# Projecting keys, values and queries of a Perceiver attention in three rounded passes over split operands

**Profiler page.** The page is one execution under the profiler, slowest core; times in us unless marked ns, Lnnn a source line. Parts: engine busy times, 40 slices in busy tenths (PEclk is TensorE's granted clock), DMA queues, the critical chain, the costliest instruction groups (busy, mean ns, idle before and its releaser), DMA issues.

```text
span 978.1 us, 13155 instructions
## 1 busy us (share of the span) xinstructions
PE 803.9 (82%) x4114; PEld 560.1 (57%) x4114; DVE 701.0 (72%) x1885; ACT 449.2 (46%) x896; POOL 316.5 (32%) x343
## 2 busy tenths in 40 slices
PE   4999999799979996869995878999966517999990
PEld 2654674277427643747773455667654516888870
DVE  5689877987797678564554745667687977777776
ACT  2377356535643574333332335353622305676760
POOL 2000010020002002275553583333341455676740
PEclk9899999999999999788997889999997657999995
DMA  7000000000000000427994710000000412564718
GB/s 257 22 1 22 22 1 22 22 22 1 22 1 1 10 13 0 172 120 219 297 251 108 246 54 12 1 21 2 22 1 0 167 49 60 185 225 161 250 59 268
DMA packets 47795, 82.89 MB, mean 85 GB/s; under 512 B 5648, under 2 KB 36368, under 8 KB 47472
## 3 DMA queue, kind: packets, MB, share of 16 engines
q1 hardware_dynamic: 39664, 60.15, 18.0%
q0 software_dynamic: 7632, 20.85, 7.4%
q10 hardware_dynamic: 432, 1.05, 0.3%
HBM read 60.14 MB, written 21.89 MB: 84 GB/s over the span
## 4 chain that ended last, share of the span: by engine, by line
PE 45%; DVE 31%; ACT 9%; issue 5%; POOL 4%; DMA 4%; DVEq 0%; SPq 0%; ACTq 0%; POOLq 0%
DVE psums L1750 6%; PE ring_psum L569 4%; PE ring_psum L554 4%; PE acc_psum L613 3%; PE ring_psum L601 3%; PE ring_psum L784 2%; PE ring_psum L846 2%; PE ring_psum L865 2%; PE ring_psum L796 2%; PE acc_psum L784 2%; ACT probs L1328 2%; PE ring_psum L984 2%; PE ring_psum L1006 2%; PE ring_psum L640 2%; DMA xg<-l_rows,source 1%
## 5 line engine op out<-in xcount | busy, mean ns | idle before, releaser
L1750 DVE TENSOR_TENSOR psums<-psums,probs 128x1024 f32<-128x1024 f32 x88 | 107.7, 1224 | 23.6 <-ACT probs L1328 15.0
L1328 ACT ACTIVATE probs<-ring_psum,mbias,rkey 128x512 f32<-128x512 f32 x128 | 89.2, 781 | 26.3 <-PE ring_psum L601 19.5
L613 PE MATMUL acc_psum<-probs,vals 128*64 128x512 f32 x384 | 93.8, 610 | 0.0
L1160 POOL TENSOR_SCALAR rowhot<-iota,rrow 128x128 f16<-128x128 f32 x24 | 14.0, 604 | 190.8 <-DVE rtile L1828 130.4
L1256 POOL DMA_INDIRECT y_choices<-y,y_to x40 | 42.8, 1070 | 46.2 <-DVE y L2293 37.0
L1184 POOL DMA_INDIRECT xg<-h_rows,source x47 | 44.5, 947 | 37.1 <-PE ring_psum L776 33.2
L601 PE MATMUL ring_psum<-qhi,khi 64*128 64x512 f32 x192 | 44.7, 455 | 12.7 <-ACT probs L1328 5.1
L1328 ACT ACTIVATE probs<-ring_psum,lbias,rkey 128x512 f32<-128x512 f32 x64 | 44.8, 780 | 17.3 <-PE ring_psum L601 14.4
L1243 POOL DMA_INDIRECT xg<-l_rows,source x40 | 47.5, 1187 | 14.9 <-issue 9.1
L984 PE MATMUL ring_psum<-eT_parts,w_parts 128*128 128x320 f32 x288 | 48.5, 323 | 3.6 <-issue 2.3
L846 PE MATMUL ring_psum<-ctx_t,uT 128*128 128x512 f32 x100 | 48.5, 623 | 2.8 <-ACT uT L1418 1.6
(11 more groups left out here) (396 smaller groups left out, 2053.4 us busy)
## 6 DMA issues: line engine op xcount, KB each, us to landing
w<-in_w SPq DMA_DIRECT2D x32, 512.0 KB, 7.3
y_rows<-ysb SPq DMA_DIRECT2D x47, 128.0 KB, 3.9
ctx_in<-in_ctx SPq DMA_DIRECT2D x8, 512.0 KB, 3.9
e_gu<-in_e_gu SPq DMA_DIRECT2D x1, 4096.0 KB, 13.8
ctx_t<-in_ctxT SPq DMA_DIRECT2D x8, 512.0 KB, 5.4
ctx_n<-in_ctx SPq DMA_DIRECT2D x8, 512.0 KB, 5.7
y_choices<-zeros SPq DMA_DIRECT2D x1, 4096.0 KB, 15.7
y_both<-y_choices SPq DMA_DIRECT2D x16, 256.0 KB, 5.9
```

The source lines that it names most:

```text
L613: last = pe.matmul(acc_psum[h * DH0:(h + 1) * DH0, m % 2, :], vals[:, j, (2 * p + h) * DH0:(2 * p + h + 1) * DH0], probs[:, n % NPROB, h, ...
L1328: act.activation(probs[:, n % NPROB, h, :], ring.bank(key), ACT.Exp, bias=lbias[:, :] if j < TB else mbias[:, b, j - TB:j - TB + 1], scale ...
L1750: dve.tensor_tensor(dst, dst, src, ALU.add).then_inc(psums_added, 1)
```

**Timings so far.**

- time before, median of 3 runs: 974.25 us (973.56 to 977.5)
- profiled execution, its own time: 979.82 us
- its span in the profile: 978.1 us
- granted TensorE clock, mean of the span: 0.913 of full
- TensorE busy: 803.9 us (82%)
- VectorE busy: 701.0 us (72%)
- ScalarE busy: 449.2 us (46%)
- GpSimd busy: 316.5 us (32%)
- chain that ended last, by engine: PE 45%, DVE 31%, ACT 9%

**Task.**

```python
# x: (4, 512, 256) latents, ctx: (4, 1024, 256), 4 heads of 64
xn = layernorm(ctx, ln_x_g, ln_x_b)
ln = layernorm(x, ln_l_g, ln_l_b)
q = ln @ W_q                                               # 256 x 256
kv = jnp.concatenate([xn @ W_kv, ln @ W_kv], axis=1)       # 256 x 512
k, v = (kv[..., :256], kv[..., 256:])
qn = rmsnorm(q, q_gamma) * SCALE                           # per head
kn = rmsnorm(k, k_gamma)
sim = jnp.einsum('bhid,bhjd->bhij', qn, kn)                # 512 x 1536 per head
attn = jax.nn.softmax(where(mask, sim, -big), axis=-1)
out = jnp.einsum('bhij,bhjd->bhid', attn, v)
x = x + out @ W_out + b_out
...
```

**Change tried.** The weights are split once into a high part (rounded to F32R by ScalarE) and a low part (the rest, by GpSimd). ScalarE now moves both banks of a turned group, rounded, to xhi. VectorE makes the rest for both banks in two instructions each: first bank times gain minus xhi into rden, then plus bias into xlo. Each f32 product becomes three in F32R: xhi with the high weights, xhi with the low ones, xlo with the high ones. Both banks of a turned group are released by VectorE's first instruction.

```diff
@@ buffers
-        xnT = place(at, "xnT", [P, 2, KC, S])
+        xhi = place(at, "xhi", [P, 2, KC, S], F32R)
+        xlo = place(at, "xlo", [P, 2, KC, S], F32R)
...
@@ TensorE
             def project_keys(g):
-                for k in range(KC):
-                    ring.wait_evacuated(pe, ("xT", g, k))
+                pe.wait_ge(x_high, KC * (g + 1))
                 for p in range(NPAIR):
                     bank = ring.take(pe, ("kT", g, p))
+                    cols_of = slice(p * P, (p + 1) * P)
                     for k in range(KC):
-                        last = pe.matmul(bank, wkv[:, k, p * P:(p + 1) * P], xnT[:, g % 2, k, :],
-                                         start=(k == 0), stop=(k == KC - 1))
+                        for part in range(2):
+                            pe.matmul(bank, wkv_parts[:, part, k, cols_of], xhi[:, g % 2, k, :], start=(k == 0 and part == 0), stop=False)
+                    if p == 0:
+                        pe.wait_ge(x_low, KC * (g + 1))
+                    for k in range(KC):
+                        last = pe.matmul(bank, wkv_parts[:, 0, k, cols_of], xlo[:, g % 2, k, :], start=False, stop=(k == KC - 1))
                     last.then_inc(unit_done, 1)
...
             def token_major(key, g, i, w):
                 bank = ring.take(pe, key)
                 for t in range(2):
+                    rows_of = slice((2 * i + t) * P, (2 * i + t + 1) * P)
+                    dst = bank[:, t * D:(t + 1) * D]
                     for k in range(KC):
-                        last = pe.matmul(bank[:, t * D:(t + 1) * D],
-                                         xnT[:, g % 2, k, (2 * i + t) * P:(2 * i + t + 1) * P], w[:, k, :],
-                                         start=(k == 0), stop=(k == KC - 1))
+                        for part in range(2):
+                            pe.matmul(dst, xhi[:, g % 2, k, rows_of], w[:, part, k, :], start=(k == 0 and part == 0), stop=False)
+                        last = pe.matmul(dst, xlo[:, g % 2, k, rows_of], w[:, 0, k, :], start=False, stop=(k == KC - 1))
                 last.then_inc(unit_done, 1)
...
@@ GpSimd, once, ahead of its first work on the rows
+            for i, (parts, full) in enumerate(weight_parts):
+                pool.wait_ge(w_high, i + 1)
+                pool.tensor_tensor(parts[:, 1, :, :], full[:, :, :], parts[:, 0, :, :].bitcast(F32), ALU.subtract).then_inc(w_low, 1)
...
@@ ScalarE
+            act.wait_ge(wkv_loaded, 16)
+            for i in range(2):
+                act.activation(wkv_parts[:, 0, :, i * D:(i + 1) * D], wkv[:, :, i * D:(i + 1) * D], ACT.Copy).then_inc(w_high, 1)
+            act.wait_ge(wq_loaded, 16)
+            act.activation(wq_parts[:, 0, :, :], wq[:, :, :], ACT.Copy).then_inc(w_high, 1)
...
             def evac_turned(g):
-                ring.wait_done(act, ("xT", g, 1))
...
-                act.activation(xnT[:, g % 2, 1, :], ring.bank(("xT", g, 1)), ACT.Identity, bias=col(n + "_b1"),
-                               scale=col(n + "_g1")).then_inc(ring.evacuated(("xT", g, 1)), 1)
+                for k in range(KC):
+                    ring.wait_done(act, ("xT", g, k))
+                    act.activation(xhi[:, g % 2, k, :], ring.bank(("xT", g, k)), ACT.Identity, bias=col(f"{n}_b{k}"),
+                                   scale=col(f"{n}_g{k}")).then_inc(x_high, 1)
...
@@ VectorE
             def evac_turned(g):
...
-                dve.tensor_scalar(xnT[:, g % 2, 0, :], ring.bank(key), col(n + "_g0"), col(n + "_b0"),
-                                  ALU.mult, ALU.add).then_inc(ring.evacuated(key), 1)
+                if g >= 4:
+                    dve.wait_ge(attn_evacuated, NPAIR * ((g - 1) // 3))
+                for k in range(KC):
+                    key = ("xT", g, k)
+                    dve.wait_ge(x_high, KC * g + k + 1)
+                    if g or k:
+                        dve.wait_ge(x_low, KC * g + k)
+                    dve.scalar_tensor_tensor(rden[:, :], ring.bank(key), col(f"{n}_g{k}"), xhi[:, g % 2, k, :].bitcast(F32),
+                                             ALU.mult, ALU.subtract).then_inc(ring.evacuated(key), 1)
+                    ring.wait_evacuated(dve, key)
+                    dve.tensor_scalar(xlo[:, g % 2, k, :], rden[:, :], col(f"{n}_b{k}"), None, ALU.add).then_inc(x_low, 1)
```

More of the change, by code:

```diff
@@ L205, in build @@
         phase_at = at[0]
-        wq = place(at, "wq", [P, KC, D])
-        wkv = place(at, "wkv", [P, KC, 2 * D])
+        wq_parts = place(at, "wq_parts", [P, 2, KC, D], F32R)
+        wkv_parts = place(at, "wkv_parts", [P, 2, KC, 2 * D], F32R)
         wout = place(at, "wout", [P, KC, D])
         xn = place(at, "xn", [P, 2, TB, D])
-        xnT = place(at, "xnT", [P, 2, KC, S])
+        xhi = place(at, "xhi", [P, 2, KC, S], F32R)
+        xlo = place(at, "xlo", [P, 2, KC, S], F32R)
         khi = place(at, "khi", [P, NPAIR, KT0 * P], F32R)
@@ L228, in build @@
         probs = place(at, "probs", [P, NPROB, 2, S])
+        wkv = nc.alloc_sbuf_tensor_at("wkv", [P, KC, 2 * D], F32, offset=probs_at)
+        wq = nc.alloc_sbuf_tensor_at("wq", [P, KC, D], F32, offset=probs_at + KC * 2 * D * 4)
         qsq = nc.alloc_sbuf_tensor_at("qsq", [P, TB, D], F32, offset=probs_at + (NPROB - 1) * 2 * S * 4)
@@ L314, in build @@
         small_loaded = sem("small_loaded")
-        wa_loaded = sem("wa_loaded")
+        wkv_loaded = sem("wkv_loaded")
+        wq_loaded = sem("wq_loaded")
+        wout_loaded = sem("wout_loaded")
+        w_high = sem("w_high")
+        w_low = sem("w_low")
+        x_high = sem("x_high")
+        x_low = sem("x_low")
         wb_loaded = sem("wb_loaded")
@@ L560, in project_rows @@
                     for i in range(2):
-                        token_major(("q", g, i), g, i, wq[:, :, :])
+                        token_major(("q", g, i), g, i, wq_parts)
                 for i in range(2):
-                    token_major(("v", g, i), g, i, wkv[:, :, D:2 * D])
+                    token_major(("v", g, i), g, i, wkv_parts[:, :, :, D:2 * D])
             def token_major(key, g, i, w):
@@ L702, in _ @@
             transposes(0)
-            pe.wait_ge(wa_loaded, 48)
+            pe.wait_ge(w_high, 1)
+            pe.wait_ge(w_low, 1)
             for b in range(B):
@@ L708, in _ @@
                     transposes(g + 1)
+                    pe.wait_ge(w_high, 3)
+                    pe.wait_ge(w_low, 3)
+                    pe.wait_ge(wout_loaded, 16)
                 project_rows(g)
@@ L1161, in row_onehots @@
                 last.then_inc(rowhot_ready, 1)
+            weight_parts = [(wkv_parts[:, :, :, 0:D], wkv[:, :, 0:D]), (wkv_parts[:, :, :, D:2 * D], wkv[:, :, D:2 * D]), (wq_parts, wq)]
+            for i, (parts, full) in enumerate(weight_parts):
+                pool.wait_ge(w_high, i + 1)
+                pool.tensor_tensor(parts[:, 1, :, :], full[:, :, :], parts[:, 0, :, :].bitcast(F32), ALU.subtract).then_inc(w_low, 1)
             add_bias(0)
@@ L1260, in _ @@
         def _(act):
-            act.dma_start(wkv[:, :, :], a["wkv"]).then_inc(wa_loaded, 16)
+            act.dma_start(wkv[:, :, :], a["wkv"]).then_inc(wkv_loaded, 16)
             act.wait_ge(zero_made, 1)
             act.activation(act_warm[:, :], zero16[:, :], ACT.Exp)
-            act.dma_start(wq[:, :, :], a["wq"]).then_inc(wa_loaded, 16)
-            act.dma_start(wout[:, :, :], a["wout"]).then_inc(wa_loaded, 16)
+            act.dma_start(wq[:, :, :], a["wq"]).then_inc(wq_loaded, 16)
+            act.dma_start(wout[:, :, :], a["wout"]).then_inc(wout_loaded, 16)
+            act.wait_ge(wkv_loaded, 16)
[3 more added lines that the diff above has]
+            act.activation(wq_parts[:, 0, :, :], wq[:, :, :], ACT.Copy).then_inc(w_high, 1)
             act.wait_ge(small_loaded, 48)
             def evac_turned(g):
-                ring.wait_done(act, ("xT", g, 1))
                 n = "ln_l" if g % 3 == 0 else "ln_x"
@@ L1690, in evac_turned @@
             def evac_turned(g):
-                key = ("xT", g, 0)
-                ring.wait_done(dve, key)
                 n = "ln_l" if g % 3 == 0 else "ln_x"
@@ L1753, in normalize_attention @@
                 key, m = ("den", b, p), b * NPAIR + p
+                dve.wait_ge(x_low, KC * (min(3 * b + 3, NG - 1) + 1))
                 ring.wait_done(dve, key)
```

**Effect.** Run time went up by 0.75%.

| | before | after |
|---|---|---|
| median, us | 974.25 | 981.9 |
| lowest and highest, us | 973.56, 977.5 | 980.13, 984.7 |
| ratio to before, 95% interval | | 1.0075 [1.0049, 1.0101] |
| profiled execution: its own time, its span, us | 979.82, 978.1 | 982.92, 981.2 |
| granted TensorE clock | 0.913 | 0.903 |

The change costs 7.65 us; by the interval of the ratio it can be 4.8 to 9.8. Five runs of each kernel stand behind the medians. The profiled execution of before lies 5.6 us above its median, so the two traces differ by only 3.1 us: they are read here for the place, and the timed ratios for the size.

The account below looks back on a forecast made before the run. Between batches TensorE sets the pace until the queries are turned, then VectorE until the exponentials' sums. Three batch changes, each 1 us gained to 0.5 lost, and 1.5 us lost in batch 0 sum to about zero: 973.5 us, range 966 to 981.

Parts of the forecast that it names:

- in batch 0 VectorE runs without slack through the first groups: 1.5 us lost: First groups of batch 0: VectorE has no idle time to hide its added work, so 1.5 us are lost.
- The split weights fall into idle time: Splitting the weights into high and low parts, like ScalarE's extra moves, was claimed to fall into idle time.
- 1 us gained to 0.5 lost: Each of three batch changes: TensorE's savings against waits and VectorE's additions, net 1 us gained to 0.5 lost.
- Two waits: Batch changes: output projection waits for VectorE; TensorE waits for the next group's normalized rows, which come 1 us later.
- About 0.75 us less for each of 28 sets: TensorE's products: rounded passes take some 0.75 us less for each of 28 sets, about 20 us of TensorE.
- 1.8 us more per group: VectorE's 0.80 us move becomes two subtractions and two additions, 2.6 us: 1.8 us more per group, 22 us over twelve.
- The strongest way to slower: VectorE sets the chain throughout, 22 us, 996 us: Whole kernel: VectorE sets the chain throughout, all 22 us show, 996 us; chance of slower 0.20.

**Why the prediction was wrong.**

The prediction was "no difference", 973.5 us with a range of 966 to 981; measured were 981.9 us, 0.75% slower.

**Main cause.** VectorE's added work. In the three-pass kernel VectorE makes the low half of the turned rows with two subtractions and two additions per group; giving VectorE its single move back, with all three passes kept, brought the time from a ratio of 1.0075 to 0.997 of the kernel before, about 10 us. The traces of single executions show where (us; f32 products means that VectorE's added work is kept):

| stretch | before | changed | single move back | f32 products |
|---|---|---|---|---|
| start to first sum of exponentials | 59.19 | 64.28 | 59.11 | 66.86 |
| attention of batch 0 | 46.56 | 48.18 | 49.20 | 46.01 |
| between batches, three together | 110.57 | 108.33 | 103.05 | 114.51 |
| attention of batches 1 to 3 | 172.15 | 171.01 | 172.52 | 171.41 |
| sum | 388.47 | 391.80 | 383.88 | 398.79 |

From the third column to the second, VectorE's work costs 5.2 us at the start and 5.3 between the batches, and the attention gives 2.5 back: 7.9 us in all. From the first to the third, the rounded products save 7.5 us between the batches and nothing at the start, and the attention of batch 0 loses 2.6. So between the batches the saving covers VectorE's work. Ahead of the first sum it does not: beside VectorE's added work the rounded products give 2.6 us there (64.28 for 66.86). With the single move back for the first four of twelve groups alone, the first sum started at 59.02 us and the time was 1.0006 of before: 6.8 us of the 10 by the ratios, but only 3.7 of the 7.9 by the traces. The share of the start in the whole loss is therefore not settled more closely than that.

**The step that failed: "in batch 0 VectorE runs without slack through the first groups: 1.5 us lost".** The mechanism was named, the size was off by more than three times: the first sum of exponentials starts at 64.28 us instead of 59.19, 5.1 us later. VectorE before and after at the start, after with one instruction of GpSimd:

```profile
24.67 1.40 DVE L1665 BATCH_NORM_STATS2 st<-ctx_in 128x6 f32<-128x256 f32 x4
...
44.52 1.41 DVE L1733 SCALAR_TENSOR_TENSOR qlo<-ring_psum,gqk,qhi 128x512 fp32r<-128x512 f32 x2 [2.85 <-ACT qhi L1316]
...
56.08 0.81 DVE L1696 TENSOR_SCALAR xnT<-ring_psum,cols 128x512 f32<-128x512 f32 x1
...
59.19 0.69 DVE L1748 COPY psums<-probs 128x1024 f32<-128x1024 f32 x1
```

```profile
8.37 1.27 POOL L1185 TENSOR_TENSOR wq_parts<-wq,wq_parts 128x512 fp32r<-128x512 f32 x1
8.47 1.18 DVE L1672 TENSOR_SCALAR nwt<-nwt 128x4 int32<-128x4 int32 x1
...
17.68 1.40 DVE L1694 BATCH_NORM_STATS2 st<-ctx_in 128x6 f32<-128x256 f32 x4
...
29.31 1.40 DVE L1694 BATCH_NORM_STATS2 st<-ctx_in 128x6 f32<-128x256 f32 x4
...
47.73 1.41 DVE L1769 SCALAR_TENSOR_TENSOR qlo<-ring_psum,gqk,qhi 128x512 fp32r<-128x512 f32 x2 [2.27 <-ACT qhi L1345]
...
59.32 0.75 DVE L1730 SCALAR_TENSOR_TENSOR rden<-ring_psum,cols,xhi 128x512 f32<-128x512 f32 x1
...
64.28 0.69 DVE L1784 COPY psums<-probs 128x1024 f32<-128x1024 f32 x1
```

Read down the two fences: the statistics of group 2 are 4.6 us late, mainly after two groups' low halves and a stall at 8.47 us (next); the stretch with the rounded products of group 1 gets 1.4 back, so the low queries are 3.2 us late; the low half of group 3 then stands right ahead of the first sum and adds 1.9. By the forecast's own 1.8 us per group, the four groups moved ahead of the first sum add 7.2 us; it charged 1.5 and did not say what would hide the rest. The rounded products hid 2.6: with f32 products and VectorE's work kept, the first sum comes at 66.86 us, 7.7 later than before. No more was to be had from them there: with VectorE's single move back, it comes at 59.11 us, no earlier than in the kernel before.

**"The split weights fall into idle time".** A term put at nothing. VectorE's instruction at 8.47 us took 1.0 us longer than its usual 0.17 and ended with GpSimd's splitting of the query weights (8.37 to 9.64 us). With the single move back a stall of 1.35 us stood at the same place, and VectorE was 1.3 us late at the statistics of group 2; at the low queries it had made that up.

**The attention of batch 0.** The forecast had no loss there; it took 1.6 us longer. It was long with VectorE's single move back too (49.20 us), and not with f32 products (46.01), so this comes with the rounded products. TensorE's granted clock was 0.50 at the first scores (last section).

**"1 us gained to 0.5 lost" at each batch change.** Measured in the two traces: 0.9 lost, 0.35 gained, 2.8 gained. The first is worse than the forecast, the second within it, the third better: no next batch follows there, so VectorE makes two groups' low halves in it and not three (argued from its list, not tested). Two waits came as forecast: between batches 0 and 1 the output projection waited 0.56 us for VectorE, and TensorE 1.14 us for the next normalized rows. Together the three changes gained 2.2 us, so the loss does not lie in this step.

**"About 0.75 us less for each of 28 sets".** 0.6 us, so 17 us instead of 20. Only a part reaches the end: with f32 products put back and VectorE's work kept, the kernel took 1.0118 of before, so the saving is worth 4 us there by the ratios and 7 by the traces; with VectorE's single move it is worth 2.9 and 4.6. The rest becomes waiting and a slower TensorE. The groups of the trace (busy, mean ns, idle before and its releaser) show it, TensorE before, then after:

```profile
L601 PE MATMUL ring_psum<-qhi,khi 64*128 64x512 f32 x192 | 44.7, 455 | 12.7 <-ACT probs L1328 5.1 <-DVE rden L1756 4.7 <-DVE xnT L1696 2.6
...
L540 PE MATMUL ring_psum<-ident,xn 128*128 128x128 f32 x96 | 15.3, 312 | 13.7 <-DVE xn L1686 13.7
```

```profile
L616 PE MATMUL ring_psum<-qhi,khi 64*128 64x512 f32 x192 | 46.8, 479 | 15.1 <-DVE rden L1730 5.9 <-ACT probs L1357 4.7 <-DVE rden L1793 3.3
...
L549 PE MATMUL ring_psum<-ident,xn 128*128 128x128 f32 x96 | 16.6, 329 | 22.1 <-DVE xn L1715 22.1
```

TensorE's wait for normalized rows grew from 13.7 to 22.1 us, and its wait ahead of these scores from 12.7 to 15.1, in which that for VectorE's move out of a bank went from 2.6 to 5.9: 10.8 us more in these two groups. And TensorE was busy only 8.0 us less, not 17. In the first layer its mean granted clock was 0.94 instead of 0.97; clock times busy time (0.97 of 344.5 us before, 0.94 of 336.4 after) is 18 us less, an estimate from these figures that fits the 17.

**"1.8 us more per group".** Two groups of three cost about that (two at 0.75 and two at 0.49, for 0.80: 1.7 us). But once per batch the first addition takes 1.47 to 1.53 us, as GpSimd scales the queries at that moment; the forecast had no such term.

**"The strongest way to slower: VectorE sets the chain throughout, 22 us, 996 us".** Too much: 8 to 10 us of VectorE's 24 showed, and the rounded products gave 3 to 5 of them back. At the first two batch changes VectorE's idle time ahead of the low queries took up a part; it fell from 2.86 to 0.19 us.

What stays open: how the 8 to 10 us split between the additions' own time and the stalls behind GpSimd. Leaving out the additions takes both away at once (ratio 0.9978), and no run parted them. Nor did a run part the rounded products from the lower clock that went with them.

**What to carry to other kernels.**

Making matmuls cheaper by splitting operands moves work to the engine that makes the low halves; before counting TensorE's saving, look stretch by stretch at which engine the next one waits for, above all at the start, where here the saving covered only 2.6 of 7.7 us. An engine that is 98% busy in a stretch can have a rival only a few us behind it: here 6 us more on VectorE made it the busier one (92% beside 89%), and taking them away again shortened that stretch by 2.5 us. Count the instructions on that engine: of the four per group, leaving out the two additions of the bias took back nearly all of the loss (ratio 0.9978, against 0.997 with VectorE's single move). Whether the bias can be folded in elsewhere no run tried.

**What the runs showed of the hardware that was not expected.**

An addition from SBUF to SBUF took 0.49 us on VectorE for 512 f32 columns, but 1.47 us when GpSimd's multiplication of 1.91 us had begun 0.71 us earlier; it ended 0.27 us after that one did. The subtraction that reads PSUM took its usual 0.75 us beside the same GpSimd instruction, which began 0.07 us after it. At 8.47 us a tiny VectorE instruction of 4 columns took 1.18 us instead of about 0.17, beside GpSimd's splitting of the weights. The Trainium skill, "SBUF — State Buffer", section "SBUF: two separate sides", says that VectorE in its two-port mode and GpSimd take turns at one pair of ports, whoever comes first holding it for the whole instruction. The trace agrees: the addition came second and took 1.47 us against 0.49; in which mode it ran no row shows.

TensorE ran slower after it had waited. In the changed kernel's timeline, TensorE, at the first scores:

```profile
57.90 0.40 PE L616 MATMUL ring_psum<-qlo,khi 64*128 64x512 f32 x2
60.22 0.80 PE L616 MATMUL ring_psum<-qhi,khi 64*128 64x512 f32 x2 [1.92 <-DVE rden L1730]
...
63.63 0.66 PE L616 MATMUL ring_psum<-qhi,khi 64*128 64x512 f32 x2
64.05 0.66 PE L616 MATMUL ring_psum<-qhi,klo 64*128 64x512 f32 x2
64.48 0.66 PE L616 MATMUL ring_psum<-qlo,khi 64*128 64x512 f32 x2
...
68.42 0.39 PE L616 MATMUL ring_psum<-qlo,khi 64*128 64x512 f32 x2
68.65 0.39 PE L616 MATMUL ring_psum<-qhi,khi 64*128 64x512 f32 x2
```

After a wait of 1.92 us for VectorE's move, pairs of scores start 0.42 to 0.43 us apart, where they start 0.23 apart later; the granted clock was 0.50 from 60.2 to 64.3 us, the lower of its two levels, and 1.00 from 67.9 to 72.0. The same place in the kernel before, and in the changed kernel with VectorE's single move back:

```profile
57.04 0.50 PE L601 MATMUL ring_psum<-qhi,khi 64*128 64x512 f32 x2 [0.77 <-DVE xnT L1696]
...
57.81 0.43 PE L601 MATMUL ring_psum<-qhi,khi 64*128 64x512 f32 x2
58.04 0.42 PE L601 MATMUL ring_psum<-qhi,klo 64*128 64x512 f32 x2
```

```profile
56.96 0.80 PE L615 MATMUL ring_psum<-qhi,khi 64*128 64x512 f32 x2 [1.95 <-DVE xhi L1723]
...
58.38 0.66 PE L615 MATMUL ring_psum<-qhi,khi 64*128 64x512 f32 x2
58.81 0.66 PE L615 MATMUL ring_psum<-qhi,klo 64*128 64x512 f32 x2
```

Before, the wait was 0.77 us and the clock stayed at 1.00; with the single move back it was 1.95 us and the clock fell to 0.50; with f32 products there were waits of 0.74 and 1.03 us, and the clock stayed at 1.00. The rounded products bring TensorE to its first scores earlier, ahead of VectorE's move (with the single move back at 54.05 us, before at 55.31), so that it waits longer. This goes with the 1.6 us that the attention of batch 0 lost in the trace. No run tested the clock by itself.
